# Four layers on one core: the resampling's last columns in groups of 12 channels, constant products moved from that loop to layer 3

## The chip, the cores and the metric

The kernel runs on one core of a Trainium2 chip. The metric is the device time of one execution in microseconds. Before the change it is 6238.78 us, the median of 3 runs (6230.79 to 6245.25).

## The reference, cut to what matters

Eight images of 128 channels and 64 x 64 pixels go through four layers: a non-local attention (layer 0), a convolution with Fourier mixing (layer 1), a convolution with resampling (layer 2) and a linear attention with two 1 x 1 products (layer 3). The change touches the end of layer 2 and the middle of layer 3:

```python
x = conv_general_dilated(x, w, (1, 1), ((2, 2), (2, 2))) + b_conv + bias      # 66 x 66
x = _sep_pass(x, up_filter, axis=2, up=2, pad=(9, 8), gain=2.0)               # 138 rows
x = _sep_pass(x, up_filter, axis=3, up=2, pad=(9, 8), gain=2.0)               # 138 columns
x = jnp.where(x >= 0, x, 0.2 * x) * sqrt(2)
x = _sep_pass(x, down_filter, axis=2, down=2)
x = _sep_pass(x, down_filter, axis=3, down=2)                                 # 64 x 64
...
kv = jnp.einsum('bhnd,bhne->bhde', k, v) / N                                  # layer 3
```

## The kernel before

The program of each engine is written out by hand and ordered by semaphores; one loop runs over the 8 images (below: batches 0 to 7). Within a batch, `layers` runs the stages one after another on TensorE: `conv1`, `spectra`, `gates`, `channel_attention`, `inverse`, `conv2`, `rows_first`, `past`, `resample`, `keys_values`, `mlp`.

The resampling upsamples the image to 138 x 138, applies the leaky ReLU and filters down. TensorE's array takes 128 columns of the widened image at most, so the image is cut: `resample` handles columns 0 to 127, two channels at a time, and `past` handles the last `NR` = 10 columns of all 128 channels. `rows_first` prepares the input of both; its last transposes give `XrH` and `XrL`, a high and a low half of the 10 columns of each channel, channels side by side.

`past(b)` walks over `NRG` groups of `RC` = 8 channels. Three functions in three engines make one group's chain:

- `up(g)` on TensorE: three products (L558 to L560) of `RC * NR` = 80 stationary columns with the 138-column upsampling matrix, into bank 0 or 1 by turns (`g % 2`).
- ScalarE's Relu (L888) writes `RlR`, and VectorE (L1158) adds 0.2 times the bank, which gives `YtR`; both have two buffers.
- `down(g)` on TensorE: two float32 products (L568) with the downsampling matrix `dnr` into bank 6 or 7, then VectorE's `kept(g)` (L1151) copies the bank to `Zr`.

`up(g)` waits until `YtR` of group g - 2 is written (the bank is read until then). In the loop `down(g - 2)` stands behind `up(g)`. Between the two stands `keep_warm(bank[2], 2)`: two products of constants with 512 columns (L289) whose result nobody reads. The loop makes 18 turns (16 groups and 2 more for the last `down`s), and then waits for the last copy.

`keep_warm` is called in other places too. In `keys_values`, TensorE makes the tokens (L650) and, three turns later, the products of keys and values (L658, `product`), which wait for VectorE's normalised `kvn`. Behind the last `product` stand two constant products and the small chain L675, L680, L685, L689, each of which waits for a VectorE step. VectorE reads the last of the resampled image from bank 1 many turns before the end of this loop; `mlp` (L704 on) uses bank 1 next.

Of the kernel before, what the change touches and what calls it, by code (L numbers as in the profile page):

```python
# [5 lines left out]
B, C, H, W = 8, 128, 64, 64  # L6
# [23 lines left out]
HU = 2 * HC + 6  # L30
HK = HU // 2
NR = HU - 128
WR = (128 - 12) // 2 + 1
RC = 8
NRG = C // RC
CROWS = 6
NR2 = HC // CROWS
HEADS, HD = 8, 16
# [1 line left out]
GAIN = float(np.sqrt(2.0))  # L40
NG3 = N // 256
# [6 lines left out]
GS = 13  # L48
SETUP = 12
START = 4  # L50


def rep(ap, dim, n):
# [5 lines left out]
def build(nc, T, out):  # L59
# [3 lines left out]
    with ctx:  # L63
# [31 lines left out]
        dnr = sb("dnr", [RC * NR, RC, W - WR])  # L95
# [189 lines left out]
        def _(pe):  # L285

            def keep_warm(to, n):
                for _ in range(n):
                    pe.matmul(to[:, :], w3H[:, 0, :], w3H[:, 0:4, :], start=True, stop=True)  # L289
# [262 lines left out]
            def past(b):  # L552
                def up(g):
                    if g >= 2:
                        pe.wait_ge(ry_done, b * NRG + (g - 1))
                    chans = slice(g * RC * NR, (g + 1) * RC * NR)
                    ps = bank[g % 2][0:RC * NR, 0:HU]
                    pe.matmul(ps, xrH[:, chans], upH[:, :], start=True, stop=False)  # L558
                    pe.matmul(ps, xrH[:, chans], upL[:, :], start=False, stop=False)
                    pe.matmul(ps, xrL[:, chans], upH[:, :], start=False, stop=True).then_inc(r1_ready, 1)  # L560

                def down(g):
                    pe.wait_ge(ry_done, b * NRG + (g + 1))
                    if g >= 2:
                        pe.wait_ge(zr_done, b * NRG + (g - 1))
                    n = RC * (W - WR)
                    for h in range(2):
                        last = pe.matmul(bank[6 + g % 2][0:HK, h * n:(h + 1) * n], YtR[:, g % 2, h * HK:(h + 1) * HK], dnr[:, :, :], start=True, stop=True)  # L568
                    last.then_inc(r3_ready, 1)

                xrH, xrL = [t[:, :, :].rearrange("p c k -> p (c k)") for t in (XrH, XrL)]
                pe.wait_ge(xt_dve, (b + 1) * XT)
                for g in range(NRG + 2):
                    if g < NRG:
                        up(g)
                    keep_warm(bank[2], 2)
                    if g >= 2:
                        down(g - 2)
                pe.wait_ge(zr_done, (b + 1) * NRG)


# [60 lines left out]
            def keys_values(b):  # L642

                def tokens(q):
                    pe.wait_ge(s4_act, b * 4 + (q // 4 + 1))
                    pe.wait_ge(s4_dve, b * 4 + (q // 4 + 1))
                    if q >= 4:
                        pe.wait_ge(kvn_done, b * NG3 + (q - 3))
                    for s in range(2):
                        last = pe.matmul(psT[q % 4][:, s * 2 * C:(s + 1) * 2 * C], X[:, 2 * q + s::W // 2], wkvc[:, :], start=True, stop=True)  # L650
                    last.then_inc(tok_ready, 1)


                def product(q):
                    pe.wait_ge(kvn_done, b * NG3 + (q + 1))
                    for s in range(2):
                        for h in range(2):
                            last = pe.matmul(bank[4 + h][0:CH + 1, 0:CH + 1], kvn[:, q % 2, 4 * s + 2 * h, :], kvn[:, q % 2, 4 * s + 2 * h + 1, :],  # L658
                                             start=q == 0 and s == 0, stop=q == NG3 - 1 and s == 1)
                    last.then_inc(kv_ready, 1)  # L660


                down_rows(b, 0)
                down_rows(b, 1)
                for q in range(NG3 + 3):
                    if q % 2 == 0 and q // 2 + 2 < 8:
                        down_rows(b, q // 2 + 2)
                    if q < NG3:
                        tokens(q)
                    if q >= 3:  # L670
                        product(q - 3)
                keep_warm(bank[2], 2)
                pe.wait_ge(kv_step, 4 * b + 1)
                for h in range(2):
                    last = pe.matmul(bank[6][0:CH + 1, h * CH:(h + 1) * CH], kvt[:, h, :], lnk[:, h, :], start=True, stop=True)  # L675
                last.then_inc(kv_step, 1)
                keep_warm(bank[2], 2)
                pe.wait_ge(kv_step, 4 * b + 3)
                for h in range(2):
                    last = pe.matmul(bank[7][0:CH, h * CH:(h + 1) * CH], kvt[:, 2 + h, 0:CH], lnv[:, h, :], start=True, stop=True)  # L680
                last.then_inc(kv_step, 1)
                keep_warm(bank[2], 2)
                pe.wait_ge(kvm_done, b + 1)
                for h in range(2):
                    last = pe.matmul(bank[0][:, 0:C], KVm[:, h, :], wq[:, h, :], start=h == 0, stop=h == 1)  # L685
                last.then_inc(m_ready, 1)
                keep_warm(bank[2], 2)
                pe.wait_ge(mi_done, b + 1)
                pe.matmul(bank[0][:, C:2 * C], MI[:, :], o1t[:, :], start=True, stop=True).then_inc(gt_ready, 1)  # L689
# [57 lines left out]
        def _(act):  # L747
# [126 lines left out]
            def layer2(b):  # L874
                for r in range(NR2):
                    act.wait_ge(c2_ready, b * NR2 + (r + 1))
                    act.activation(Xc[:, r * CROWS * HC:(r + 1) * CROWS * HC], bank[r % 2][:, 0:CROWS * HC], ACT.Identity, bias=b3[:, 2:3]).then_inc(c2_done, 1)
                act.wait_ge(xr_padded, b + 1)
                for q in range(XT):
                    n = min(4, HC - 4 * q) if q < 17 else min(4, NR - 4 * (q - 17))  # L880
                    to = XhH[:, 4 * q:4 * q + n, :] if q < 17 else XrH[0:HC, :, 4 * (q - 17):4 * (q - 17) + n].rearrange("p c k -> p k c")
                    act.wait_ge(xt_ready, b * XT + (q + 1))
                    act.activation(to, bank[2 + q % 4][0:HC, 0:n * C].rearrange("p (w c) -> p w c", w=n), ACT.Copy).then_inc(xt_act, 1)
                for g in range(NRG):
                    act.wait_ge(r1_ready, b * NRG + (g + 1))
                    if g >= 2:
                        act.wait_ge(ry_done, b * NRG + (g - 1))
                    act.activation(RlR[:, g % 2, :], bank[g % 2][0:RC * NR, 0:HU], ACT.Relu, scale=0.8 * GAIN).then_inc(rr_done, 1)  # L888

                def saved(G, s):  # L890
                    act.wait_ge(s1_ready, G + 1 + START)
                    act.activation(S1H[0:HC, s, :], bank[s][0:HC, 0:2 * HU], ACT.Copy).then_inc(s1h_done, 1)  # L892

                def relus(G, s):
                    act.wait_ge(s2_ready, G + 1)
                    act.wait_ge(y_done, G - 1 + START)
                    act.activation(Rl[:, s, :], bank[2 + 2 * s][:, 0:2 * HU], ACT.Relu, scale=0.8 * GAIN).then_inc(relu_done, 1)

                G0 = b * NGR
                act.wait_ge(xg_padded, b + 1)  # L900
                saved(G0, 0)
                saved(G0 + 1, 1)
                relus(G0, 0)
                with act.Fori(0, NGR // 2 - 1) as j:
                    for s in range(2):
                        G = b * NGR + j * 2 + s
                        saved(G + 2, s)
                        relus(G + 1, 1 - s)
                relus(G0 + (NGR - 1), 1)
# [54 lines left out]
        def _(v):  # L964
# [159 lines left out]
            def layer2(b):  # L1124
# [23 lines left out]

                def kept(g):
                    v.wait_ge(r3_ready, b * NRG + (g + 1))  # L1150
                    v.tensor_copy(Zr[:, :, :, g * RC:(g + 1) * RC],  # L1151
                                  bank[6 + g % 2][0:HK, 0:2 * RC * (W - WR)].rearrange("p (h c w) -> p h w c", h=2, c=RC)).then_inc(zr_done, 1)

                for g in range(NRG):
                    v.wait_ge(rr_done, b * NRG + (g + 1))
                    if g >= 2:
                        v.wait_ge(r3_ready, b * NRG + (g - 1))
                    v.scalar_tensor_tensor(out=YtR[:, g % 2, :], in0=bank[g % 2][0:RC * NR, 0:HU], scalar=0.2 * GAIN, in1=RlR[:, g % 2, :],  # L1158
                                           op0=ALU.mult, op1=ALU.add).then_inc(ry_done, 1)
                    if g >= 2:  # L1160
                        kept(g - 2)
# [306 lines left out]
```

## Time and profile before

| | |
|---|---|
| time, median of 3 runs | 6238.78 us |
| time of the profiled execution | 6261.03 us |
| its span, first to last instruction | 6259.1 us |
| mean granted TensorE clock | 0.982 of 2.4 GHz |
| busy: TensorE, VectorE, ScalarE, GpSimd | 95%, 69%, 60%, 48% |
| share of the chain that ended last: TensorE | 82% |

The profile is of one execution. Times in its rows count from the start of the span. "PEclk" is the granted TensorE clock as a share of 2.4 GHz: 1.00 is 2.4 GHz and 0.50 is 1.2 GHz, and there is nothing between them except as a mean over a stretch. A matmul's row shows a start that can be trusted and an end that includes the pipeline, so the time that TensorE needs for a piece of work is read as the distance between starts.

### The profile page before, as it was taken

Reading aid. Unit: us, or ns where it says so; the run is one execution under the profiler, and the core shown is the slowest. Engines: PE = TensorE matmul, PEld = TensorE weight load, DVE = VectorE, ACT = ScalarE, POOL = GpSimd, SP = SyncE. Lnnn points to the kernel's source line nnn. Section 1 sums busy time; section 2 is a strip of 40 time slices with the busy share of each in tenths; the row PEclk is TensorE's granted clock in tenths of the full one; section 3 lists DMA queues with packets and bytes.
Section 4 is the critical chain, followed back from the end, with each engine's and each line's share of the span. In section 5 each row is a group of like instructions: output and inputs, shape, how many; then the busy total and the mean of one; then the engine's idle time right before and its main releaser. Section 6 shows DMA issues by size and latency. Waiting matters only on the chain.

```text
span 6259.1 us, 128223 instructions
## 1 busy us (share of the span) xinstructions
PE 5934.5 (95%) x37720; PEld 4649.7 (74%) x37720; DVE 4321.5 (69%) x8510; ACT 3744.1 (60%) x7171; POOL 3030.6 (48%) x3196
## 2 busy tenths in 40 slices
PE   7999999999999999999999999999999999999999
PEld 5777967778577786778867788677886778867788
DVE  7963689636896468954689546895468954689546
ACT  5864468644686446864368644686436864468643
POOL 5870258602586026860268602686126861268512
PEclk9999999999999999999999999999999999999999
DMA  0000000000000000000000000000000000000000
GB/s 28 1 1 1 1 28 1 1 1 1 28 1 1 1 7 22 1 1 1 5 24 1 1 1 13 16 1 1 1 13 16 1 1 1 18 11 1 1 1 14
DMA packets 22914, 42.59 MB, mean 7 GB/s; under 512 B 3965, under 2 KB 5703, under 8 KB 22343
## 3 DMA queue, kind: packets, MB, share of 16 engines
q1 hardware_dynamic: 22343, 35.75, 1.8%
q8 instruction: 264, 4.33, 0.3%
q14 instruction: 307, 2.51, 0.1%
HBM read 18.96 MB, written 16.78 MB: 6 GB/s over the span
## 4 chain that ended last, share of the span: by engine, by line
PE 82%; DVE 7%; issue 5%; ACT 5%; DMA 1%; SPq 0%; POOL 0%; DVEq 0%; ACTq 0%; POOLq 0%
PE bank L326 8%; PE bank L339 8%; PE bank L528 7%; PE bank L340 7%; PE bank L399 7%; PE bank L369 7%; PE bank L421 4%; PE bank L609 4%; PE bank L639 4%; PE bank L289 2%; DVE mx L988 2%; PE bank L589 2%; PE bank L599 1%; PE bank L650 1%; PE bank L441 1%
## 5 line engine op out<-in xcount | busy, mean ns | idle before, releaser
L1026 DVE TENSOR_TENSOR PL<-bank,PH 128x512 fp32r<-128x512 f32 x2048 | 1391.5, 682 | 99.9 <-ACT PH L789 99.1
L988 DVE TENSOR_REDUCE mx<-bank 128x1 f32<-128x512 f32 x2048 | 1383.4, 681 | 93.3 <-PE bank L326 92.8
L789 ACT ACTIVATE PH<-bank 128x512 fp32r<-128x512 f32 x2048 | 1223.8, 598 | 145.6 <-ACT bank L779 19.3
L779 ACT ACTIVATE bank<-bank 128x512 f32<-128x512 f32 x2048 | 1207.1, 589 | 151.0 <-PE bank L340 148.5
L1325 POOL TENSOR_TENSOR sumA<-sumA,PH 128x512 f32<-128x512 f32 x896 | 1174.7, 1311 | 115.7 <-ACT PH L789 111.5
L1325 POOL TENSOR_TENSOR sumB<-sumB,PH 128x512 f32<-128x512 f32 x768 | 996.0, 1297 | 33.6 <-ACT PH L789 33.4
L326 PE MATMUL bank<-PhS,ThH 128*128 128x512 f32 x2048 | 832.5, 413 | 55.3 <-DVE PhS L977 31.2
L339 PE MATMUL bank<-ThH,PhS 128*128 128x512 f32 x2048 | 837.6, 409 | 38.6 <-DVE PL L1026 36.2
L399 PE MATMUL bank<-PH,gA 128*128 128x512 f32 x2048 | 816.2, 399 | 1.3 <-ACT YH L772 1.3
L369 PE MATMUL bank<-PL,gA 128*65 128x512 f32 x2048 | 812.9, 397 | 1.7 <-DVE PL L1026 1.3
L340 PE MATMUL bank<-ThL,PhA 66*128 66x512 f32 x2048 | 812.4, 397 | 0.0
L326 PEld LDWEIGHTS bank<-PhS,ThH 128*128 128x128 f32 x2048 | 389.1, 191 | 361.6 <-issue 235.6
L339 PEld LDWEIGHTS bank<-ThH,PhS 128*128 128x128 f32 x2048 | 384.5, 188 | 247.3 <-DVE PL L1026 156.1
L1385 POOL CAST XgH<-XhH 66x132 fp32r x512 | 207.3, 405 | 580.8 <-PE bank L591 462.0
L399 PEld LDWEIGHTS bank<-PH,gA 128*128 128x128 f32 x2048 | 386.6, 189 | 104.3 <-issue 15.9
L340 PEld LDWEIGHTS bank<-ThL,PhA 66*128 66x128 f32 x2048 | 386.1, 189 | 58.6
L892 ACT ACTIVATE S1H<-bank 66x276 fp32r<-66x276 f32 x512 | 203.2, 397 | 276.3 <-PE bank L591 276.3
L369 PEld LDWEIGHTS bank<-PL,gA 128*65 128x65 f32 x2048 | 282.2, 138 | 101.7 <-DVE PL L1026 7.3
L609 PE MATMUL bank<-dnw_sb,Yt 128*69 128x64 f32 x4096 | 345.7, 227 | 9.9 <-DVE Yt L1169 9.9
L1334 POOL MEMSET PhA<- 2x4096 f32 x8 | 28.0, 3504 | 641.8 <-DVE tt L1242 640.2
L1371 POOL MEMSET XrH<- 64x1280 f32 x8 | 9.3, 1166 | 672.1 <-DVE X_sb L1119 672.1
L609 PEld LDWEIGHTS bank<-dnw_sb,Yt 128*69 128x69 f32 x4096 | 310.3, 142 | 23.0 <-DVE Yt L1169 12.8
(246 smaller groups left out, 11846.1 us busy)
## 6 DMA issues: line engine op xcount, KB each, us to landing
X_sb<-x SPq DMA_DIRECT2D x64, 256.0 KB, 3.9
out<-oo SPq DMA_DIRECT2D x64, 256.0 KB, 3.0
w<-w SPq DMA_DIRECT2D x1, 576.0 KB
w<-w SPq DMA_DIRECT2D x1, 288.0 KB
wkv<-wkv SPq DMA_DIRECT2D x1, 128.0 KB
dnm_sb<-dnm SPq DMA_DIRECT2D x1, 69.0 KB
wlastH_sb<-wlastH SPq DMA_DIRECT2D x1, 65.0 KB
ident_sb<-ident SPq DMA_DIRECT2D x1, 64.0 KB
```

What stands on the lines that cost most here:

```text
L326: pe.matmul(psA[s % 2][:, :], ThH[:, j * BW + t * 128:j * BW + (t + 1) * 128], PhS[:, k * BW:(k + 1) * BW], start=True, stop=True).then_in ...
L339: pe.matmul(psS[T % NS][:, :], PhS[:, i * 128:(i + 1) * 128], ThH[:, blk], start=True, stop=False)
L340: pe.matmul(psS[T % NS][:, :], PhA[:, i * 128:(i + 1) * 128], ThL[:, blk], start=False, stop=True).then_inc(s_ready, 1)
L369: pe.matmul(psYL[0:CB + 1, :], gA[:, i, 0:CB + 1], PL[:, T % NPL, :], start=i == 0, stop=i == MC - 1).then_inc(pvL_done, 1)
L399: pe.matmul(psYH[:, :], gA[:, i, 1:2 * CB + 1], PH[:, T % NPH, :], start=i == 0, stop=i == MC - 1).then_inc(pvH_done, 1)
L528: last = pe.matmul(bank[r % 2][:, 0:CROWS * HC], wt[:, t, :], part[:, CROWS * r + ky:CROWS * r + ky + CROWS, kx:kx + HC], start=n == 0, st ...
L609: last = pe.matmul(bank[6 + s][0:HK, (c * 2 + h) * W:(c * 2 + h + 1) * W], Yt[:, s, c * HU + h * HK:c * HU + (h + 1) * HK], dnw[:, :], sta ...
L779: act.activation(psS[T % NS][:, :], psS[T % NS][:, :], ACT.Exp).then_inc(exp_done, 1)
L789: act.activation(PH[:, T % NPH, :], psS[T % NS][:, :], ACT.Copy).then_inc(ph_done, 1)
L988: v.reduce_max(mx8[:, j % 2, t, k:k + 1], psA[s % 2][:, :], AX.X).then_inc(a_used, 1)
L1026: v.tensor_tensor(PL[:, T % NPL, :], psS[T % NS][:, :], PH[:, T % NPH, :].bitcast(f32), ALU.subtract).then_inc(pl_done, 1)
L1325: pool.tensor_tensor(to, of, PH[:, T % NPH, :].bitcast(f32), ALU.add).then_inc(sum_step, 1)
```

## The change

Groups have 12 channels in place of 8, so 128 channels make 11 groups (ten of 12, the last of 8). A new function `chans(g)` gives a group's channels, and each slice uses it: 120 stationary columns in `up`, 120 rows and 60 columns in `down`, 120 elements a row in the copy to `Zr`. The matrix `dnr`, which the host lays out as a block diagonal, grows with `RC`. The two constant products leave the loop of `past`; four stand once behind the loop, ahead of the wait for the last copy. In `keys_values` two constant products into bank 1 stand behind each of the last four `product`s (turns 15 to 18).

```diff
-RC = 8
-NRG = C // RC
+RC = 12
+NRG = -(-C // RC)
...
+def chans(g):
+    return min(RC, C - RC * g)
...
                 def up(g):
                     if g >= 2:
                         pe.wait_ge(ry_done, b * NRG + (g - 1))
...
-                    chans = slice(g * RC * NR, (g + 1) * RC * NR)
-                    ps = bank[g % 2][0:RC * NR, 0:HU]
+                    of = slice(g * RC * NR, (g * RC + chans(g)) * NR)
+                    ps = bank[g % 2][0:chans(g) * NR, 0:HU]
...
                 for g in range(NRG + 2):
                     if g < NRG:
                         up(g)
-                    keep_warm(bank[2], 2)
                     if g >= 2:
                         down(g - 2)
+                keep_warm(bank[2], 4)
                 pe.wait_ge(zr_done, (b + 1) * NRG)
...
                     if q >= 3:
                         product(q - 3)
+                    if q >= NG3 - 1:
+                        keep_warm(bank[1], 2)
                 keep_warm(bank[2], 2)
                 pe.wait_ge(kv_step, 4 * b + 1)
```

On TensorE in the middle of `past`, the order before is this (`dnr_sb` is the downsampling matrix, `w3H_sb` the operand of the constant products; the number at a tile's name is its buffer):

```order
L558 MATMUL bank1<-upH_sb,XrH_86 80x138
L559 MATMUL bank1<-upL_sb,XrH_86 80x138
L560 MATMUL bank1<-upH_sb,XrL_87 80x138
L289 MATMUL bank2<-w3H_sb 128x512 x2
L568 MATMUL bank7<-dnr_sb,YtR_90 69x40 x2
```

After the change the same place has one group after another, with nothing between `up` and `down`:

```order
L562 MATMUL bank1<-upH_sb,XrH_86 120x138
L563 MATMUL bank1<-upL_sb,XrH_86 120x138
L564 MATMUL bank1<-upH_sb,XrL_87 120x138
L572 MATMUL bank7<-dnr_sb,YtR_90 69x60 x2
L562 MATMUL bank0<-upH_sb,XrH_86 120x138
L563 MATMUL bank0<-upL_sb,XrH_86 120x138
L564 MATMUL bank0<-upH_sb,XrL_87 120x138
```

The line numbers moved by 4; the constant products are gone from here, and the products have 120 and 60 columns.

At the end of the loop in `keys_values` on TensorE, before (`kvn_sb` holds normalised keys and values; 16 products of the last four turns stand in one row):

```order
L650 MATMUL bank<-wkvc_sb,X_sb 128x256 x2
L658 MATMUL bank<-kvn_sb 65x65 x4
L650 MATMUL bank<-wkvc_sb,X_sb 128x256 x2
L658 MATMUL bank<-kvn_sb 65x65 x16
L289 MATMUL bank<-w3H_sb 128x512 x2
L675 MATMUL bank<-lnk_sb,kvt_sb 65x64 x2
```

And after the change:

```order
L662 MATMUL bank<-kvn_sb 65x65 x4
L293 MATMUL bank<-w3H_sb 128x512 x2
L659 REGISTER_ALU
L662 MATMUL bank<-kvn_sb 65x65 x4
L293 MATMUL bank<-w3H_sb 128x512 x4
L681 MATMUL bank<-lnk_sb,kvt_sb 65x64 x2
```

Between the last products there are now two constant ones each, and ahead of L681 (L675 before) there are four in place of two.

## Rows read from the trace of the kernel before

**Rows 1.** The page: busy time of each engine, and the chain that ended last.
```profile
PE 5934.5 (95%) x37720; PEld 4649.7 (74%) x37720; DVE 4321.5 (69%) x8510; ACT 3744.1 (60%) x7171; POOL 3030.6 (48%) x3196
...
PE 82%; DVE 7%; issue 5%; ACT 5%; DMA 1%; SPq 0%; POOL 0%; DVEq 0%; ACTq 0%; POOLq 0%
```

**Rows 2.** Windows, one per batch, from `past`'s first product to `resample`'s first.
```profile
core 0: us, PE busy (x) PEld busy (x) DVE busy (x) ACT busy (x) POOL busy (x), PEclk, DMA share, GB/s
604.03:624.26 20.23, 19.71 (x148) 16.61 (x149) 7.31 (x32) 4.51 (x16) 1.47 (x4) 0.84 0.00 1
1383.54:1402.49 18.95, 18.44 (x148) 15.57 (x149) 7.31 (x32) 4.51 (x16) 1.48 (x4) 0.91 0.00 1
2161.44:2178.82 17.38, 16.86 (x148) 14.31 (x149) 7.31 (x32) 4.51 (x16) 1.48 (x4) 1.00 0.01 1
...
sum 155.80, PE 151.68 PEld 128.01 DVE 58.47 ACT 36.08 POOL 11.78; mean PE 18.96 PEld 16.00 DVE 7.31 ACT 4.51 POOL 1.47
```

**Rows 3.** Windows, same columns: the low spell around batch 0's start of `past`.
```profile
603.48:610.30 6.82, 6.27 (x28) 5.15 (x29) 1.54 (x5) 1.13 (x4) 1.47 (x4) 0.50 0.00 0
```

**Rows 4.** Timeline (start, length, engine, line): one turn of `past` at full clock.
```profile
611.30 0.27 PE L558 MATMUL bank<-upH_sb,XrH 128*80 128x138 f32 x1
...
611.48 0.23 PE L560 MATMUL bank<-upH_sb,XrL 128*80 128x138 f32 x1
...
611.55 0.67 PE L289 MATMUL bank<-w3H_sb 128*128 128x512 f32 x2
...
611.75 0.28 ACT L888 ACTIVATE RlR<-bank 80x138 f32<-80x138 f32 x1 [0.70 <-PE bank L560]
...
612.06 0.39 PE L568 MATMUL bank<-dnr_sb,YtR 80*69 80x40 f32 x4
...
612.28 0.27 PE L558 MATMUL bank<-upH_sb,XrH 128*80 128x138 f32 x1
```

**Rows 5.** Timeline: `past`'s start in batch 0, and one turn at 1.2 GHz.
```profile
604.03 0.40 PE L558 MATMUL bank<-upH_sb,XrH 128*80 128x138 f32 x1 [2.76 <-DVE XrL L1146]
...
605.05 0.30 DVE L1158 SCALAR_TENSOR_TENSOR YtR<-bank,RlR 80x138 f32<-80x138 f32 x1 [1.07 <-ACT RlR L888]
...
608.53 0.38 PE L558 MATMUL bank<-upH_sb,XrH 128*80 128x138 f32 x1
...
608.98 1.15 PE L289 MATMUL bank<-w3H_sb 128*128 128x512 f32 x2
...
609.93 0.56 PE L568 MATMUL bank<-dnr_sb,YtR 80*69 80x40 f32 x4
...
610.33 0.27 PE L558 MATMUL bank<-upH_sb,XrH 128*80 128x138 f32 x1
```

**Rows 6.** Timeline: `resample`'s first product in batch 0.
```profile
624.26 0.28 PE L589 MATMUL bank<-upH_sb,XgH 128*66 128x138 f32 x1 [0.52 <-DVE Zr L1151]
```

**Rows 7.** Timeline: `resample` in its steady state, batch 0.
```profile
628.98 0.66 PE L609 MATMUL bank<-dnw_sb,Yt 128*69 128x64 f32 x8
...
629.45 0.26 PE L589 MATMUL bank<-upH_sb,XgH 128*66 128x138 f32 x1
...
630.77 0.26 PE L589 MATMUL bank<-upH_sb,XgH 128*66 128x138 f32 x1
```

**Rows 8.** Windows, columns as above: from the last but two `product` to L704, each batch.
```profile
779.26:786.28 7.02, 6.43 (x49) 4.36 (x49) 3.44 (x12) 0.82 (x1) 0.00 (x0) 1.00 0.00 0
...
3110.74:3121.36 10.62, 10.03 (x48) 7.32 (x49) 3.45 (x12) 0.82 (x1) 0.00 (x0) 0.57 0.00 0
...
sum 65.42, PE 61.28 PEld 43.48 DVE 27.59 ACT 6.59 POOL 0.00; mean PE 7.66 PEld 5.43 DVE 3.45 ACT 0.82 POOL 0.00
```

**Rows 9.** Timeline of TensorE: the last `product`s and L675, batch 0.
```profile
780.24 0.69 PE L658 MATMUL bank<-kvn_sb 128*65 128x65 f32 x8 [0.30 <-DVE kvn_sb L1219]
...
781.23 0.69 PE L658 MATMUL bank<-kvn_sb 128*65 128x65 f32 x8 [0.30 <-DVE kvn_sb L1219]
781.72 0.71 PE L289 MATMUL bank<-w3H_sb 128*128 128x512 f32 x2
782.36 0.45 PE L675 MATMUL bank<-lnk_sb,kvt_sb 65*65 65x64 f32 x4
```

More of the change, by code:

```diff
@@ L555, in up @@
                         pe.wait_ge(ry_done, b * NRG + (g - 1))
-                    chans = slice(g * RC * NR, (g + 1) * RC * NR)
-                    ps = bank[g % 2][0:RC * NR, 0:HU]
-                    pe.matmul(ps, xrH[:, chans], upH[:, :], start=True, stop=False)
-                    pe.matmul(ps, xrH[:, chans], upL[:, :], start=False, stop=False)
-                    pe.matmul(ps, xrL[:, chans], upH[:, :], start=False, stop=True).then_inc(r1_ready, 1)
+                    of = slice(g * RC * NR, (g * RC + chans(g)) * NR)
+                    ps = bank[g % 2][0:chans(g) * NR, 0:HU]
+                    pe.matmul(ps, xrH[:, of], upH[:, :], start=True, stop=False)
+                    pe.matmul(ps, xrH[:, of], upL[:, :], start=False, stop=False)
+                    pe.matmul(ps, xrL[:, of], upH[:, :], start=False, stop=True).then_inc(r1_ready, 1)
                 def down(g):
@@ L565, in down @@
                         pe.wait_ge(zr_done, b * NRG + (g - 1))
-                    n = RC * (W - WR)
+                    n, k = chans(g) * (W - WR), chans(g) * NR
                     for h in range(2):
-                        last = pe.matmul(bank[6 + g % 2][0:HK, h * n:(h + 1) * n], YtR[:, g % 2, h * HK:(h + 1) * HK], dnr[:, :, :], start=True, stop=True)
+                        last = pe.matmul(bank[6 + g % 2][0:HK, h * n:(h + 1) * n], YtR[0:k, g % 2, h * HK:(h + 1) * HK], dnr[0:k, 0:chans(g), :], start=True, stop=True)
                     last.then_inc(r3_ready, 1)
@@ L887, in layer2 @@
                         act.wait_ge(ry_done, b * NRG + (g - 1))
-                    act.activation(RlR[:, g % 2, :], bank[g % 2][0:RC * NR, 0:HU], ACT.Relu, scale=0.8 * GAIN).then_inc(rr_done, 1)
+                    act.activation(RlR[0:chans(g) * NR, g % 2, :], bank[g % 2][0:chans(g) * NR, 0:HU], ACT.Relu, scale=0.8 * GAIN).then_inc(rr_done, 1)
                 def saved(G, s):
@@ L1150, in kept @@
                     v.wait_ge(r3_ready, b * NRG + (g + 1))
-                    v.tensor_copy(Zr[:, :, :, g * RC:(g + 1) * RC],
-                                  bank[6 + g % 2][0:HK, 0:2 * RC * (W - WR)].rearrange("p (h c w) -> p h w c", h=2, c=RC)).then_inc(zr_done, 1)
+                    v.tensor_copy(Zr[:, :, :, g * RC:g * RC + chans(g)],
+                                  bank[6 + g % 2][0:HK, 0:2 * chans(g) * (W - WR)].rearrange("p (h c w) -> p h w c", h=2, c=chans(g))).then_inc(zr_done, 1)
                 for g in range(NRG):
@@ L1157, in layer2 @@
                         v.wait_ge(r3_ready, b * NRG + (g - 1))
-                    v.scalar_tensor_tensor(out=YtR[:, g % 2, :], in0=bank[g % 2][0:RC * NR, 0:HU], scalar=0.2 * GAIN, in1=RlR[:, g % 2, :],
+                    k = chans(g) * NR
+                    v.scalar_tensor_tensor(out=YtR[0:k, g % 2, :], in0=bank[g % 2][0:k, 0:HU], scalar=0.2 * GAIN, in1=RlR[0:k, g % 2, :],
                                            op0=ALU.mult, op1=ALU.add).then_inc(ry_done, 1)
```

## The prediction

> **What bounds the kernel now.** I read the page first. TensorE is busy for 95% of the span and carries 82% of the chain that ended last [rows 1], so what TensorE does in order is what counts. The stages of a batch follow one another on it, and a microsecond saved in `past` is saved eight times. Then the windows by stage. `past` takes 155.8 us over the eight batches, with a busy share of 97% [rows 2]. It takes 17.38 us where the clock is 1.00 throughout and up to 20.23 us where part of it runs at 0.50. The mean is 19.5 us. At full clock one turn takes 0.98 us (611.30 to 612.28). `up` holds TensorE for 0.25, the two constant products for 0.51 (611.55 to 612.06) and `down` for 0.22 [rows 4]. So half of each turn is work that nobody reads, and it isn't cover for a longer wait either: ScalarE starts 0.45 after `up`, and the whole chain of a group is done long before TensorE comes back to it two turns later. The loop is bound by TensorE's own order.
>
> **The clock.** In batch 0 TensorE waits 2.76 us for VectorE's last `XrL` [rows 5] just ahead of `past`. The granted clock falls to 0.50 (1.2 GHz) at 603.48, and is back to 1.00 at 610.30 [rows 3]. The low spell falls on five batches in that length; two batches (1 and 4) have half of it, and batch 2 has none [rows 2], of which three are shown. The wait isn't touched by the change, so the spell will come about as often.
>
> **The new loop at full clock.** Without the constant products TensorE's work for a group is `up`, 0.25, and `down`. `down` now streams 60 columns where it had 40. The nearest row is `resample`'s product of 64 columns with the same 69 stationary ones, 0.47 for eight records (628.98 to 629.45), so 0.235 for four [rows 7], against 0.22 with 40 columns. Scaled by columns it would be 0.33, which is the other bound. I take 0.24, since rows with 64 and 40 columns nearly agree. Two groups take 0.98 of TensorE, at most 1.16. `up` now has 120 stationary columns in place of 80, while the 138 columns that stream stay. Its cost is between 0.25 and, if the load decided it, 1.5 times that; the constant products, with 128 stationary columns, need 0.51 for 2 x 512 streamed ones [rows 4], a pace that leaves no room for a load that isn't covered, so I keep 0.25. The other end would add 0.13 to a chain of which five follow one another, 5 us over all batches.
>
> Now the chain of one group must be compared. From the start of `up` to ScalarE's start it is 0.45, the Relu takes 0.28 [rows 4], VectorE's step 0.30 [rows 5], and I add 0.05 for each of the two handoffs. The sum is 1.13. `up(g)` waits for `YtR` of g - 2, so 1.13 is the least time for two groups. It is over TensorE's 0.98. The loop goes from one bound to another: a group costs 0.565 in place of 0.98, and there are 11 in place of 16. VectorE's two steps in a group, and the copy with 120 elements in place of 80, together stay well under that.
>
> `up(10)` starts at 5 x 1.13 = 5.65 us. Its chain adds 1.13, the last `down` 0.24, the four constant products 2 x 0.51 = 1.02. That gives 8.0 us. The wait for the last copy, of which 0.52 was idle before [rows 6], now lies under the four products. So 17.4 becomes 8.0.
>
> **The new loop at 1.2 GHz.** There `up` takes 0.45 (608.53 to 608.98), the constant products 0.95, `down` 0.40 (609.93 to 610.33) [rows 5]; with 60 columns I take 0.42, at most twice 0.235. That makes 0.87 a group and 1.74 for two. The chain is 1.02 to VectorE's start, 0.30 and a handoff, 1.37 [rows 5]. So TensorE is the bound at low clock and has no gaps from the third `up` on. With the spell of batch 0, which lasts until 6.3 us into the stage, `up(2)` starts at 1.37 and `up(7)` at 5.7; the other three groups go at the full clock, `up(10)` starts at 7.6 and the stage ends at 10.0 us. The half spell costs 3.4 x (1 - 0.565 / 0.87) = 1.2, so 9.2 us.
>
> The sum over the batches is 5 x 10.0 + 2 x 9.2 + 8.0 = 76.4. I take 80, since `past`'s first microsecond is now thinner (after two `up`s TensorE waits for the first `YtR`), and batch 2 may get a spell as well. That is 155.8 - 80 = **76 us less**.
>
> **Layer 3.** From the last but two `product` to L704 a batch takes 7.02 us at full clock, and 10.62 with a low spell in it; the eight together take 65.42 [rows 8]. Eight times 7.01 is 56.1, so low spells cost 9.3 us there, all in four batches. The added constant products stand where TensorE waited for `kvn`. A `product` takes 0.49 (781.23 to 781.72) of the 0.99 between two of them [rows 9], and 0.51 of constants fill the gap. They fit within 0.02 us. If a clock that stays up is what they give, they bring up to 9.3. Behind the last `product` four stand where two stood: 781.72 + 1.02 is 782.74 against L675's 782.36. The bounds of the cost are 0 and 0.38 a batch, and I take 0.25, 2 us in all. The work ahead of L675 is one VectorE chain, so nothing else is late. I take a net gain of 6 us, with bounds of +3 (nothing gained, full cost) and -9.
>
> **Smaller terms.** `dnr` is loaded once at the start beside far larger transfers. The clock's low spells elsewhere in the batch will fall otherwise, because every stage is moved in time; the four late spells of layer 3 show what a single one is worth, up to 3.6 us [rows 8], so I put +-8 us on this.
>
> The sum is 76 + 6 = 82 us from the profiled execution's 6261.03, which gives 6179. That execution is 22 us over the median of the runs shown, so against 6238.78 the forecast is **6157 us**. By "no change" I mean within 0.2%, 12.5 us, about what this kernel's runs can tell.
>
> **A rule against the change.** The row first. In layer 3's window of batch 0 TensorE had 0.30 idle in each 0.99 and the clock stayed at 1.00; in batch 3 the same stretch, with the same gaps, has a mean of 0.57 [rows 8, 9]. So short gaps do sometimes end in a fall here, and `past` will have gaps of 0.08 a group by my sum. The Trainium skill (TensorE: Matmul & The Clock Gate, "A second HAM failure mode: psum-queue depth-cycling") says that a loop that cycles through PSUM banks with tiny idles between groups makes the clock swing between its two levels. `past` without its constant products is such a loop. The trace agrees with it in batch 3 and not in batch 0. By that rule the time would come out as in the first rival.
>
> **Rivals.**
>
> (a) The clock isn't given back inside `past`, or falls again there. Then `up(10)` starts at 1.37 + 8 x 0.87 = 8.3, its chain takes 1.37, `down` 0.42, the constants 1.9, and the stage 12.0 us. `resample` starts low. Its turn of 1.32 us is full of TensorE work (629.45 to 630.77) [rows 7], so each low microsecond costs 0.5; a spell as long as batch 0's costs 3.4. The stage and its damage are 15.4 in place of 19.5, 33 us gained in all, and nothing in layer 3: 6206 us. For it speaks the batch 3 window above, and that the old loop needed 6.3 us of dense work before the clock came back. Against it: at 1.2 GHz the new loop has no gaps either, by 1.74 against 1.37.
>
> (b) The handoffs take longer than 0.05, or `down` costs 0.33 and stands in the way of the next `up`, so that two groups take 1.4. That is 5 x 0.27 = 1.3 us a batch: 6168 us, and with an added wait on `Zr` up to 6180.
>
> (c) The constants in layer 3 keep no clock up and only cost: 9 us more, 6166 us.
>
> (d) Slower: the clock stays low in `resample`, because `past` no longer hands over an engine that was dense for ten microseconds. The stage itself would still be 12.0 against 19.5, so 7.5 us are to be lost first, which is 15 us of low clock in each batch. With 30 us of it a batch is 7.5 us longer, and the time 6299 us. Against it: `resample`'s turns are dense at either clock, and no low spell in rows 2, 3 or 8 outlasts 10 us.
>
> (e) The time doesn't move: `past` would have to be hidden behind something. But GpSimd does its work there in 1.5 us, and nothing else runs beside it [rows 2].
>
> **How the numbers follow.** I give the forecast 0.66 with its own range 6140 to 6175; (a) 0.16; (b) 0.08; (c) 0.05; (d) 0.03; (e) 0.02. The range that holds 8 in 10 reaches from 6140 (both gains in full) to 6195, which takes in (b), (c) and a part of (a), where the clock comes back late in only some batches. All but (d) and (e) are faster by more than 12.5 us: faster 0.95, same 0.03, slower 0.02.
>
> **What would show it.** Right: windows of `past` of 8 to 10.5 us; in them `up`s two groups apart by 1.13 at full clock, with TensorE idle until VectorE's `YtR`; a clock of 1.00 by 6.3 us into the stage; `resample` unchanged at its 1.32 a turn; the eight layer 3 windows near 58 us with clock 1.00. Wrong: `past` windows of 12 us or more with clock 0.50 to their end, a low spell in `resample`'s first ten microseconds, two groups 1.4 apart, or a layer 3 window over 8 us.

## The result, and the profile after

The changed kernel takes 6200.0 us (median of 4 runs, 6195.6 to 6204.0), the kernel before 6242.0 on the same chip (4 runs, 6230.8 to 6247.0). The ratio is 0.9933, with a 95% interval of 0.9917 to 0.9949. The kernel is faster, by 42 us. The forecast was 82 us less, and the measured time lies above the range of 6140 to 6195.

The page of the kernel after, the rows that answer to [rows 1]:

```profile
PE 5896.1 (95%) x37248; PEld 4628.8 (75%) x37248; DVE 4304.6 (69%) x8430; ACT 3734.1 (60%) x7131; POOL 3030.4 (49%) x3196
...
PE 82%; DVE 7%; issue 5%; ACT 5%; DMA 1%; SPq 0%; DVEq 0%; ACTq 0%; POOL 0%; POOLq 0%
```

TensorE still binds, so the stages can be added up along it. The windows of `past` in the kernel after, columns as in [rows 2]:

```profile
604.26:618.55 14.29, 14.00 (x82) 13.14 (x82) 5.51 (x22) 3.14 (x11) 1.44 (x4) 0.50 0.00 0
...
2148.38:2161.75 13.37, 12.80 (x81) 11.99 (x82) 5.50 (x22) 3.14 (x11) 1.45 (x4) 0.57 0.00 0
...
sum 112.70, PE 109.82 PEld 103.07 DVE 44.04 ACT 25.13 POOL 11.53; mean PE 13.73 PEld 12.88 DVE 5.50 ACT 3.14 POOL 1.44
```

Look at the clock column. It is 0.50 from end to end in six batches, where it was 0.84 to 1.00 before. The other two have 0.57 and 0.56, and not because the clock came back. Batch 2, split where its level changes; the third window is the start of `resample`:

```profile
2148.38:2150.30 1.92, 1.52 (x14) 1.38 (x15) 0.60 (x2) 0.68 (x3) 1.45 (x4) 1.00 0.00 0
2150.30:2161.75 11.45, 11.28 (x70) 10.61 (x69) 4.90 (x20) 2.46 (x9) 0.00 (x0) 0.50 0.00 0
2161.75:2163.95 2.20, 1.93 (x14) 1.72 (x13) 0.59 (x2) 0.79 (x2) 1.09 (x4) 0.50 0.00 0
```

In batches 2 and 4 the clock falls 1.9 and 1.7 us into the stage. In none of the eight does it rise before the stage is over. The stage gave 155.80 - 112.70 = 43.1 us, not 76.

Windows of the low spell in batch 0 of the kernel after, and of the part of it from the third `up` to the second of the four constant products behind the loop:

```profile
604.07:621.13 17.06, 16.31 (x96) 15.26 (x97) 6.53 (x25) 3.94 (x13) 2.90 (x8) 0.50 0.00 0
605.85:617.66 11.81, 11.63 (x73) 11.30 (x74) 5.21 (x21) 2.77 (x10) 0.30 (x1) 0.50 0.00 0
```

The spell lasts 17.06 us where it lasted 6.82 [rows 3]. For 11.81 us of it TensorE is busy for 11.63. Waiting is not what keeps the clock low here.

The timeline of the kernel after shows one group at 1.2 GHz, beside [rows 5]:

```profile
606.93 0.45 PE L562 MATMUL bank<-upH_sb,XrH 128*120 128x138 f32 x1
607.18 0.40 PE L563 MATMUL bank<-upL_sb,XrH 128*120 128x138 f32 x1
607.38 0.40 PE L564 MATMUL bank<-upH_sb,XrL 128*120 128x138 f32 x1
607.58 0.65 PE L572 MATMUL bank<-dnr_sb,YtR 120*69 120x60 f32 x4
608.00 0.45 PE L562 MATMUL bank<-upH_sb,XrH 128*120 128x138 f32 x1
```

A group takes 1.07 us (606.93 to 608.00): `up` 0.65, `down` 0.42. The forecast had 0.87. `down` is as forecast. `up`'s second and third product start 0.20 apart. With 80 stationary columns the three took 0.45 at this clock [rows 5], with the same 138 columns streamed. `resample`'s products, with 66 stationary columns and 138 streamed, are 0.11 to 0.12 apart at this clock:

```profile
618.66 0.32 PE L594 MATMUL bank<-upL_sb,XgH 128*66 128x138 f32 x1
618.78 0.32 PE L595 MATMUL bank<-upH_sb,XgL 128*66 128x138 f32 x1
618.89 0.32 PE L593 MATMUL bank<-upH_sb,XgH 128*66 128x138 f32 x1
```

The windows of `resample`, its sum over the eight batches, before and then after:

```profile
sum 752.06, PE 736.89 PEld 701.36 DVE 613.17 ACT 407.75 POOL 377.94; mean PE 92.11 PEld 87.67 DVE 76.65 ACT 50.97 POOL 47.24
```

```profile
sum 763.66, PE 753.34 PEld 709.38 DVE 612.68 ACT 407.74 POOL 378.25; mean PE 94.17 PEld 88.67 DVE 76.59 ACT 50.97 POOL 47.28
```

No line of `resample` was changed, yet it takes 11.6 us more. The windows of layer 3, from the first product of `down_rows` to L704 (L710 after), before and then after:

```profile
2272.76:2337.93 65.17, 59.08 (x473) 54.30 (x471) 30.96 (x76) 15.21 (x37) 0.00 (x0) 1.00 0.00 1
3049.87:3121.36 71.49, 65.75 (x473) 59.93 (x472) 31.09 (x76) 15.22 (x37) 0.00 (x0) 0.89 0.00 1
...
sum 543.91, PE 497.93 PEld 456.25 DVE 248.23 ACT 121.72 POOL 0.00; mean PE 62.24 PEld 57.03 DVE 31.03 ACT 15.21 POOL 0.00
```

```profile
714.47:779.99 65.52, 60.57 (x482) 55.47 (x480) 30.96 (x76) 15.21 (x37) 0.00 (x0) 1.00 0.00 1
...
sum 524.07, PE 484.43 PEld 443.74 DVE 247.62 ACT 121.71 POOL 0.00; mean PE 60.55 PEld 55.47 DVE 30.95 ACT 15.21 POOL 0.00
```

All eight batches have clock 1.00 now, where before one had, and 19.8 us are saved. From L704 to the next batch's `past` the seven stretches between batches went from 4184.8 to 4178.7 us, 6.1 less. The account: 43.1 - 11.6 + 19.8 + 6.1 = 57.4, and the two profiled executions are 6261.0 - 6204.0 = 57.0 apart. The medians are 42 apart: the profiled execution of before is 19.0 over its median, and that of after 4.0. So 15 of the 57 us are the chance of which executions were profiled.

### The profile page after: what moved, and what is told of

The parts are those of the page before. It is cut to its first block, busy times and chain, and to the rows that moved or that the text cites. A ratio compares the mean times of both kernels' runs of the same rounds, so it can differ in the third digit from the quotient of the medians.

```text
span 6202.2 us, 127119 instructions
## 1 busy us (share of the span) xinstructions
PE 5896.1 (95%) x37248; PEld 4628.8 (75%) x37248; DVE 4304.6 (69%) x8430; ACT 3734.1 (60%) x7131; POOL 3030.4 (49%) x3196
## 4 chain that ended last, share of the span: by engine, by line
PE 82%; DVE 7%; issue 5%; ACT 5%; DMA 1%; SPq 0%; DVEq 0%; ACTq 0%; POOL 0%; POOLq 0%
PE bank L343 8%; PE bank L330 8%; PE bank L532 7%; PE bank L344 7%; PE bank L373 7%; PE bank L403 7%; PE bank L425 4%; PE bank L613 4%; PE bank L643 4%; DVE mx L994 2%; PE bank L593 2%; PE bank L603 2%; PE bank L293 1%; PE bank L654 1%; PE bank L437 1%
## 5 line engine op out<-in xcount | busy, mean ns | idle before, releaser
L1032 DVE TENSOR_TENSOR PL<-bank,PH 128x512 fp32r<-128x512 f32 x2048 | 1386.2, 680 | 100.6 <-ACT PH L795 99.7
L403 PEld LDWEIGHTS bank<-PH,gA 128*128 128x128 f32 x2048 | 386.7, 189 | 108.2 <-issue 15.8
```

Of the source, the lines that this page charges most:

```text
L403: pe.matmul(psYH[:, :], gA[:, i, 1:2 * CB + 1], PH[:, T % NPH, :], start=i == 0, stop=i == MC - 1).then_inc(pvH_done, 1)
L1032: v.tensor_tensor(PL[:, T % NPL, :], psS[T % NS][:, :], PH[:, T % NPH, :].bitcast(f32), ALU.subtract).then_inc(pl_done, 1)
```

## The experiments

Two theories stood at the start. By the first, the clock stays low because the new loop, once at 1.2 GHz, doesn't win the full clock back; then it is enough not to lose it ahead of `past`. By the rival, the gaps of the new loop make the clock fall; then the clock would fall again in `past` whatever stands ahead of it. The runs were taken on several chips, each beside the kernel before on the same chip, which took between 6236.7 and 6253.5 us. Ratios are to that one.

### pre12: constant products under the wait ahead of `past`

```diff
+                keep_warm(bank[6], 12)
                 pe.wait_ge(xt_dve, (b + 1) * XT)
```

> The changed kernel with 12 constant products ahead of the wait that stands before the last-columns loop (12 x 0.21 us fill the 2.76 us of idle time). Theory A (the low spell is set off by that idle time, and the loop itself would run at full clock): no low spell starts within 3 us of the loop's start, the stage takes 8 to 9 us in place of 14.3, the resampling after it goes back from 95.4 to 94.0, 6200 - 8 x 6.8 = about 6145 us. Theory B (the loop's own work cannot hold the clock whatever stands ahead of it): the clock falls inside the loop, the stage takes 11 us or more, over 6165 us.

6145.7 us (4 runs, 6145.2 to 6147.6), where the kernel before takes 6253.5; ratio 0.9832, 0.9815 to 0.9848. Windows of `past`:

```profile
604.18:613.11 8.93, 8.22 (x81) 7.50 (x82) 5.51 (x22) 3.14 (x11) 1.45 (x4) 1.00 0.00 0
...
sum 71.48, PE 65.78 PEld 60.02 DVE 44.06 ACT 25.13 POOL 11.61; mean PE 8.22 PEld 7.50 DVE 5.51 ACT 3.14 POOL 1.45
```

The timeline of its TensorE ahead of the stage, and over two groups in it:

```profile
601.00 3.01 PE L293 MATMUL bank<-w3H_sb 128*128 128x512 f32 x12
604.18 0.32 PE L562 MATMUL bank<-upH_sb,XrH 128*120 128x138 f32 x1 [0.17 <-DVE XrL L1153]
...
605.43 0.33 PE L562 MATMUL bank<-upH_sb,XrH 128*120 128x138 f32 x1 [0.40 <-DVE YtR L1166]
...
605.80 0.41 PE L572 MATMUL bank<-dnr_sb,YtR 120*69 120x60 f32 x4
...
606.00 0.29 ACT L895 ACTIVATE RlR<-bank 120x138 f32<-120x138 f32 x1 [0.65 <-PE bank L564]
...
606.32 0.30 DVE L1166 SCALAR_TENSOR_TENSOR YtR<-bank,RlR 120x138 f32<-120x138 f32 x1 [0.63 <-ACT RlR L895]
...
606.68 0.33 PE L562 MATMUL bank<-upH_sb,XrH 128*120 128x138 f32 x1
...
611.87 0.41 PE L572 MATMUL bank<-dnr_sb,YtR 80*69 80x40 f32 x4 [0.17 <-DVE Zr L1158]
```

The 2.76 us of [rows 5] are 0.17 now, and `past` begins at the same time. All eight batches take 8.93 or 8.94 at clock 1.00, with idle time in the loop (8.93 against 8.22 busy). Gaps of that size don't make the clock fall in this loop, so the rival is out. Two groups are 1.25 apart, which is a chain of waits as the prediction had it, with 1.13. The difference is `up`: 0.37 lie between its start and `down`'s, in place of 0.25, and ScalarE starts 0.57 after it in place of 0.45 [rows 4]. The two handoffs to VectorE and back are 0.03 and 0.06, near the 0.05 that was taken.

### loop1, twelve_two and eights: the loop at 1.2 GHz

A long constant product is one of 512 columns. `loop1` has one in each turn, `twelve_two` two (groups of twelve as after, with before's constants beside those that the change put in), and in `eights` groups of 8 without any:

```diff
                         up(g)
+                    keep_warm(bank[2], 1)
                     if g >= 2:
```

```diff
                         up(g)
+                    keep_warm(bank[2], 2)
                     if g >= 2:
```

```diff
-RC = 12
+RC = 8
```

> The changed kernel with one constant product put back into each turn of the last-columns loop. Theory A1 (what kept the clock low was the kind of work in the loop: short streams behind stationary loads that take longer than the stream): the 512 columns of a constant product in each turn bring the clock back after the first 7 us, the stage takes 12 to 13.5 us and the resampling 94.0: about 6185 us. Theory A2 (it was gaps between the groups): there were none at 1.2 GHz (a group of 1.07 us was full of TensorE work), so a constant product only lengthens the turn by 0.45 us and the clock stays low: the stage takes 18 us or more, 6230 us.

> The changed kernel with both constant products of 512 columns back in each turn (groups of 12). With one a turn the clock stayed low for 14 to 20 us. [...] If the work of the groups of 12 is what keeps the clock down, whatever stands beside it, it takes over 22 us.

> The changed kernel with groups of 8 channels again (16 groups, no constant products in the loop). If 120 stationary columns are what makes the three products of a group take 0.65 us at 1.2 GHz against 0.45 with 80, a group here takes 0.87 and the stage at low clock throughout 16 x 0.87 + 3.5 = 17.4 us, over 3 us more than with 11 groups. If the clock comes back inside the stage, since the loads are short again, it takes 13 to 15 us. By the first 6225 us, by the second 6200 us.

`loop1` takes 6215.9 us (4 runs; ratio 0.9943, 0.9927 to 0.9960), `eights` 6219.3 (4 runs; 0.9950, 0.9933 to 0.9966), both beside 6253.5 of the kernel before; `twelve_two` takes 6197.9 in one run, beside 6236.7. One window of `past` from each, in the order `loop1`, `eights`, `twelve_two`:

```profile
1378.58:1398.60 20.02, 20.02 (x95) 17.28 (x96) 5.51 (x22) 3.14 (x11) 1.46 (x4) 0.50 0.00 0
```

```profile
603.95:620.69 16.74, 16.23 (x116) 15.43 (x117) 7.29 (x32) 4.53 (x16) 1.46 (x4) 0.50 0.00 1
```

```profile
602.91:618.21 15.30, 15.30 (x108) 13.19 (x109) 5.51 (x22) 3.14 (x11) 1.48 (x4) 0.89 0.00 0
```

In `loop1` TensorE never stands still (20.02 of 20.02), and the clock is low for the whole stage in this batch and one more; in the other six it comes back about 2 us before the stage ends. The stage takes 17.3 to 20.0 in the eight, 147.2 in all, more than after without any constant. The 12 to 13.5 us that were expected by the first theory are missed, the 18 or more of the second come nearer; one constant product a turn costs its time, and the clock is back too late to pay for it. `twelve_two` has its clock back 3.4 or 6.8 us after the fall and takes 15.3 to 16.6 us, 128.5 in all. It also has no gap in the loop (15.30 busy of 15.30), and still the clock falls once around each `past`, so it is the wait ahead that brings the fall. `eights` takes 132.5, so the groups of twelve alone are worth 19.8 in `past` at low clock, and 155.8 - 132.5 = 23.3 come from the constants leaving. Its group takes 0.87, the figure that the prediction had for twelve. Taken in the other order, the groups of twelve with the constants are worth 155.8 - 128.5 = 27.3, and the constants' leaving 15.8. But `resample` takes 749.1 in `twelve_two` and 763.7 in after, so that the constants' leaving cost 14.6 there, and the whole kernel takes about as long with them as without (6197.9 and 6200.0). What moved `resample` is asked further down.

### short_const: is it how busy TensorE is, or what it does?

The kernel before, with the two constant products of 512 columns in its loop replaced by four of 128. TensorE gets no gap by this:

```diff
-                    keep_warm(bank[2], 2)
+                    for _ in range(4):
+                        pe.matmul(bank[2][:, 0:128], w3H[:, 0, :], w3H[:, 0, :], start=True, stop=True)
```

> The kernel before (groups of 8) with the two constant products of 512 columns in each turn of the last-columns loop replaced by four of 128 columns; each loads its 128 stationary columns anew. TensorE has no gap in either, and at 1.2 GHz I expect the four to take about as long as the two did (4 x 0.21 against 0.95). Theory T (the clock comes back when TensorE has nothing but work, gaps are what keep it down): the low spell ends within 7 us as before, the stage takes 17 to 20 us. [...]

6335.4 us in one run, beside 6236.7: 99 us slower than before. A window of `past`:

```profile
2175.54:2205.51 29.97, 29.45 (x185) 29.31 (x185) 7.31 (x32) 4.52 (x16) 1.45 (x4) 0.50 0.00 1
```

TensorE is busy for 29.45 of 29.97 us at a clock of 0.50; the eight stages take 28.3 to 30.0 each, 234.0 in all. Weight loads are busy for 29.31 of them, against 14.31 to 16.61 of 17 to 20 us before [rows 2]. With the long constants in the same turn the low spell lasted 6.82 us [rows 3]. So an engine without gaps isn't what brings it back; it matters which products fill it. This is one run, but all eight batches say the same. In the timeline the four short ones take 0.84 at 1.2 GHz (615.19 to 616.03), 0.21 each, about what `up`'s products with 120 stationary columns take. They stream half the columns of the long pair, in 0.84 against 0.95 [rows 5]. At the long pair's pace they would take 0.48, so streaming alone doesn't set their time; each loads its 128 stationary columns anew.

### l3_only and pre12_no_l3: what the constants in layer 3 do

```diff
                         product(q - 3)
+                    if q >= NG3 - 1:
+                        keep_warm(bank[1], 2)
```

`l3_only` is the kernel before with this; `pre12_no_l3` is `pre12` without it.

> The kernel before with nothing but the constant products behind the last four products of keys and values. Layer 3 from its first product to its last chain took 543.9 us in the profiled execution of before and 524.1 after the change. If the constants are the reason for all of it: 524 to 527 here and 6242 - 20 = 6222 us. If they only keep the late spells away (9.3 us in four batches) and the rest came from where the other spell happens to fall: 532 to 538 here, 6233 us.

> The kernel with 12 constant products ahead of the wait, without those in layer 3. Put into the kernel before alone, they kept the late low spell away in all eight batches and cost 0.35 us in each. If that holds here, the chain behind the last product of keys and values takes up to 10.6 us in place of 7 in some batches and 0.35 less in the others: 6145 + 3 to 10 us, 6152. If the spell does not come because the batch has another length now, 6143.

`l3_only`: 6242.3 (10 runs) beside 6253.5, ratio 0.9983, 0.9971 to 0.9995. `pre12_no_l3`: 6155.9 (4 runs) beside 6240.6, 0.9858, 0.9842 to 0.9875, where `pre12` has 0.9832. Windows of layer 3 in `l3_only`:

```profile
718.21:783.73 65.52, 60.56 (x481) 55.45 (x480) 30.97 (x76) 15.23 (x37) 0.00 (x0) 1.00 0.00 1
1492.31:1560.30 67.99, 63.59 (x481) 58.02 (x479) 31.07 (x76) 15.23 (x37) 0.00 (x0) 0.95 0.00 1
...
sum 536.94, PE 499.70 PEld 456.64 DVE 248.28 ACT 121.82 POOL 0.00; mean PE 62.46 PEld 57.08 DVE 31.04 ACT 15.23 POOL 0.00
```

At full clock a batch takes 65.52 with the constants and 65.17 without: they cost 0.35, or 2.8 us in all. The late spells, which four batches had before, are gone. Together that is 543.91 - 536.94 = 7.0 us, against the 6 that the prediction had. Five batches still have a spell of about 2.5 us further up (67.99 against 65.52), which the constants don't reach. In `pre12_no_l3` late spells are back in three batches, and layer 3 takes 530.1 where `pre12` takes 526.7.

### pre12_before: the same cover in the kernel before

> The kernel before with the 12 constant products ahead of the wait that stands before the last-columns loop, and nothing else. If they keep the clock up, every batch has the 17.4 us that only batch 2 had: 8 x 17.4 = 139 in place of 155.8, about 6225 us. It tells how much of the gain of 12 constants with the change is the clock alone (17 us) and how much the change brings once the clock is up.

6225.8 us in one run, beside 6236.7. `past` takes 17.38 to 17.40 in all eight batches, 139.1 in all, so the low spells had cost the kernel before 155.8 - 139.1 = 16.7 us. The cover alone is worth 11 us, the change alone 42, and both together (`pre12`) about 105, far more than their sum.

### pre6, tiny12 and pre6_tiny6: how much cover, and what moved `resample`

`pre6` has six long products in place of twelve, `tiny12` twelve of 2 columns, and `pre6_tiny6` six of either kind:

```diff
+                for _ in range(12):
+                    pe.matmul(bank[6][:, 0:2], w3H[:, 0, :], w3H[:, 0, 0:2], start=True, stop=True)
                 pe.wait_ge(xt_dve, (b + 1) * XT)
```

> The changed kernel with 6 constant products in place of 12 ahead of the wait: 1.5 us of idle time stays. If the fall needs most of that idle time, no batch falls and the stage takes 8.9 us in all eight, 6146 us as with 12. If any idle time of over 1 us sets it off, most batches fall and the stage takes 13 to 14 us there: about 6190 us.

> The changed kernel with 12 constant products of 2 columns each in place of the 12 of 512 columns ahead of the wait. The program has as many instructions at the same places as the kernel with 12 long products, which ran the resampling's loop in 93.7 us a batch where the changed kernel needed 95.4. Theory P (where the loop lies in the program sets its turn: 1.42 us on average with 12 more products ahead, 1.45 in the changed kernel): the turns are those of 93.7 here too, and the resampling takes 94.2 to 94.5, since its start still runs at low clock. Theory C (all of the 1.4 us comes from the clock): 95.4 again. In both the stage of the last columns stays at 14.3 us, since 2 columns are next to no streaming: 6200 us by C, 6190 by P.

> The changed kernel with 6 constant products of 512 columns and 6 of 2 columns ahead of the wait. With the 6 long ones alone the resampling took 100.3 us a batch at full clock, with a gap of 0.2 us between its first two products in each other turn. Theory P (the place of the loop in the program does it): with 6 more products it takes 93.7 to 94.3, and the time falls by 8 x 6.3 = 50 us, to about 6177. If it is a rhythm that the engines fall into after a late start, it stays near 100: 6227 us.

One run each: `pre6` 6227.3 (before 6236.7), `tiny12` 6187.3 and `pre6_tiny6` 6175.3 (before 6240.6). With six long products the clock falls in seven of eight batches of `pre6`, and `past` takes 13.0 to 13.9 there and 8.93 in the eighth. Half of the cover keeps the clock up in one batch of eight. 1.47 us of the wait are left, and the fall comes after the loop has begun, 1.4 to 2.7 us into it. Batch 0 of `pre6`, the first product and then two windows:

```profile
603.59 0.33 PE L562 MATMUL bank<-upH_sb,XrH 128*120 128x138 f32 x1 [1.47 <-DVE XrL L1153]
...
603.59:605.08 1.49, 1.09 (x8) 0.94 (x9) 0.59 (x2) 0.57 (x2) 1.03 (x3) 1.00 0.00 0
605.08:617.37 12.29, 12.12 (x76) 11.45 (x76) 4.92 (x21) 2.58 (x9) 0.42 (x2) 0.50 0.00 0
```

In `tiny12` the clock falls in all eight batches. It has as many added products ahead of the wait as `pre12`, so what keeps the clock up in `pre12` is that they are long. The 6227 us of `pre6` were expected by neither theory, which had 6146 and 6190: `resample` got longer. The sums of the `resample` windows of `pre6`, `pre6_tiny6` and `tiny12`, in this order:

```profile
sum 801.99, PE 791.98 PEld 721.34 DVE 612.91 ACT 408.48 POOL 379.69; mean PE 99.00 PEld 90.17 DVE 76.61 ACT 51.06 POOL 47.46
```

```profile
sum 753.01, PE 743.21 PEld 707.14 DVE 612.61 ACT 408.41 POOL 379.15; mean PE 92.90 PEld 88.39 DVE 76.58 ACT 51.05 POOL 47.39
```

```profile
sum 751.79, PE 741.83 PEld 705.62 DVE 612.65 ACT 408.35 POOL 379.28; mean PE 92.73 PEld 88.20 DVE 76.58 ACT 51.04 POOL 47.41
```

The stage is the same code in all three, and `past` ahead of it is at low clock in `pre6` and in `pre6_tiny6`. Yet six more tiny products, which run before `past`, take 49 us out of it. The timeline shows where: the start of a turn in `pre6`, and then in `pre12`, and the starts of the two turns behind it:

```profile
650.03 0.28 PE L594 MATMUL bank<-upH_sb,XgH 128*66 128x138 f32 x1
650.28 0.28 PE L595 MATMUL bank<-upL_sb,XgH 128*66 128x138 f32 x1
...
651.55 0.26 PE L594 MATMUL bank<-upH_sb,XgH 128*66 128x138 f32 x1
...
653.09 0.28 PE L594 MATMUL bank<-upH_sb,XgH 128*66 128x138 f32 x1
```

```profile
640.96 0.28 PE L594 MATMUL bank<-upH_sb,XgH 128*66 128x138 f32 x1
641.08 0.23 PE L595 MATMUL bank<-upL_sb,XgH 128*66 128x138 f32 x1
...
642.30 0.26 PE L594 MATMUL bank<-upH_sb,XgH 128*66 128x138 f32 x1
...
643.83 0.28 PE L594 MATMUL bank<-upH_sb,XgH 128*66 128x138 f32 x1
```

In `pre6` 0.25 us lie between the first and the second product of this turn, in `pre12` 0.12, and nothing that the profile shows is waited for. The turn takes 1.52 in place of 1.34. The body of the loop, a `Fori` that the engine itself repeats, holds two turns, and the other one takes 1.54 and 1.53. The steady turns of one batch (batch 3), all at full clock, have a mean of 1.42 us in twelve of the fourteen kernels, 1.44 in after and 1.53 in `pre6`. What the edits of these kernels share is that they put another number of instructions ahead of this loop. Why its place should cost time stays open: that the fetching of its body is what costs was not tried by itself. `tiny12` is the kernel after with that shift and hardly anything else: its `past` is as in after, 112.2 against 112.7, and its `resample` takes 751.8 where after has 763.7. So 11.9 us of `resample`'s time in after go with where the loop stands. The low clock at its start is worth no more than 751.8 - 749.4 (`pre12`) = 2.4 us.

### pre12_no4: is the cover behind the loop needed?

`pre12` without the four constant products behind `past`'s loop:

```diff
-                keep_warm(bank[2], 4)
                 pe.wait_ge(zr_done, (b + 1) * NRG)
```

> The kernel with 12 constant products ahead of the wait, without the four behind the last-columns loop. At full clock these four cover a wait for the last copy, which needs less time than they do: the stage should take 8.6 in place of 8.9 us, 6143 us. If the clock falls at the resampling's start without them, that costs 1.5 to 3 us in each batch it happens in: 6155 us. The resampling's loop lies at another place in the program, too; by theory P that alone may cost 1.5 to 6.5 us a batch, up to 6195 us.

6142.0 us (4 runs, 6139.1 to 6146.8) beside 6240.6; ratio 0.9840, 0.9824 to 0.9857. `past` takes 8.61, 0.32 less a batch, and one of the eight batches has a low spell in `resample` that costs 0.8. It can't be told from `pre12`. These two are the best versions, about 1.6% under the kernel before and 1% under the changed kernel.

## Why the prediction was wrong

**What bounds the kernel**: right. TensorE's order sets the time, and what its stages save can be added up to within 0.4 us.

**The new loop at full clock**: the mechanism was right, and was seen in `pre12`, not in the kernel after. Two groups follow one another at the pace of the chain, 1.25 where 1.13 was forecast, and the stage takes 8.93 where 8.0 was. Two terms were mis-sized. `up`, kept at 0.25 for 120 stationary columns, takes 0.37, about its upper bound of 1.5 times; five pairs of groups cost 0.12 more each, 0.6 us. The last `down` starts 0.3 us later than its chain would let it, since it waits for a copy to `Zr` (611.87 in the rows of `pre12`), a wait that only rival (b) had.

**The new loop at 1.2 GHz**: this step failed, in two places. It took the clock to be back 6.3 us into the stage because it had been so before. But before, 0.95 of each 1.80 us were the long constant products [rows 5], which are what the change takes out. Without them the clock, once fallen, stayed at 1.2 GHz to the end of the stage in all eight batches. These are the windows that the prediction had named as the sign of being wrong. The gain of 76 us was 43.1. The second place is the group's cost at this clock, 1.07 in place of 0.87, for the same load of 120 columns: in batch 0 the last `up` starts 10.1 us into the stage, where the forecast's own figures give 8.3. The remark that the constants' pace "leaves no room for a load that isn't covered" was drawn from a product that streams 512 columns, and doesn't hold for one that streams 138. `pre12` shows what the clock alone was worth in this stage: 112.70 - 71.48 = 41.2 us.

**"`resample` unchanged at its 1.32 a turn"**: wrong by 11.6 us, of which at most 2.4 are the low clock at its start. The rest stood in neither the forecast nor a rival: it goes with the place of its loop in the program. The 1.32 was a misreading too, harmless here: it is the shorter of two turns that alternate, and their mean was 1.42.

**Layer 3**: the net of 6 us was right for the edit (7.0 in `l3_only`, cost 0.35 a batch where 0.25 was taken). The other 12.9 us of the 19.8 came from the spell further up, which five batches had before and none after. `l3_only` has it in five as well, so the edit doesn't remove it; what decides on it was not tried. It belongs to the +-8 us of the smaller terms. Against the medians these hold: 43.1 - 11.6 + 7.0 = 38.5 of the 42.0 us, which leaves 3.5. Against the two profiled executions they don't, because the one of before was long.

**Rival (a)**, given 0.16, is what happened: 6206 us forecast, 6200 measured. Its mechanism was right, and its number in part luck. It had 12.0 for the stage and 3.4 for the damage in `resample`, 15.4 a batch; measured are 14.1 and 1.5 (112.7 / 8 and 11.6 / 8), 15.5, two errors that cancel. The 3.4 were for a low clock, and the 1.5 are mostly the loop's place. It had no gain from layer 3 and the rest, where the two profiles show 25.9; of that 15.0 is no more than the distance between the profiled pair and the medians (57.0 - 42.0). **Rival (b)** had two groups 1.4 apart; in `pre12` it is 1.25, neither by the handoffs nor by `down` but by `up`, and its wait on `Zr` is there. It didn't decide. **(c)** is excluded by `l3_only`. **(d)** did not occur in the kernel after: no spell reached further than 2.6 us into `resample`. Its remark that no low spell outlasts 10 us is a little off: the late one of layer 3 in batch 3 of the kernel before lasts 10.2.

**The rule against the change.** In the kernel after TensorE has no gaps at low clock (11.63 busy of 11.81), and in `pre12` it has gaps and the clock stays at 1.00. The Trainium skill (TensorE: Matmul & The Clock Gate, "A second HAM failure mode: psum-queue depth-cycling") lays the swinging clock on short idles between groups of products. The prediction took rival (a)'s time from it, and that time came, but not by this cause: the clock doesn't swing in the kernel after, it stays low without idle time, and in `pre12` it stays high with it. Neither of the two kernels agrees with the rule.

The forecast gave the two ways the clock could go as 0.66 against 0.16, on the ground that the loop had no gaps. `short_const` shows that this ground carried nothing.

## What to carry to other kernels

Work that nobody reads may be holding the clock: before it is taken out, ask whether it is what brings the clock back after the wait ahead of the stage, and cover that wait first. Here the same edit was worth 42 us alone and about 105 with twelve constant products under a wait of 2.76 us, with which `past` began no later (604.18 against 604.26). And when a stage that nobody touched changes its time, compare its turns at the same clock with a kernel that has a few idle instructions more ahead of it.

## What was not expected of the hardware

- A loop can hold a clock that it can't win back. With the wait ahead of it covered, the eleven groups stay at 1.00 for 8.93 us, gaps and all; once the clock has fallen, they stay at 0.50 to the end, up to 14.29 us. To start at 1.00 isn't enough: with 2.76 or 1.47 us of the wait left open the clock still falls up to 2.7 us into the loop (batches 2 and 4 of after, seven batches of `pre6`).
- In `short_const` TensorE, busy for 29.45 of 29.97 us, stayed at 1.2 GHz through the stage, with products that stream 40 to 138 columns behind stationary operands of 69 to 128 columns.
- For short streams a wide stationary operand sets the pace: at 1.2 GHz products of 138 columns are 0.11 to 0.12 us apart with 66 stationary columns, 0.13 to 0.14 with 80 (`short_const`, `eights`) and 0.20 with 120.
- The same `resample` takes 93.6 us a batch in `pre12` and 99.7 in the batch of `pre6` that keeps its clock, both at 1.00 throughout, and 94.0 in `tiny12` against 95.5 in after, both with a low start. What differs is the instructions ahead of its hardware loop.
